# Sums of absolute weights: a third load slot, and absolute values written in place

### Which function is being tuned?

```python
def _quantize(W):
    gamma = jnp.mean(jnp.abs(W))
    return jnp.clip(jnp.round(W / (gamma + EPS)), -1.0, 1.0)
Wq1 = _quantize(W1)                       # W1: 4096 x 1024
Wq2 = _quantize(W2)                       # W2: 1024 x 4096
h = jax.nn.relu(jnp.einsum('bsd,fd->bsf', x, Wq1) + b1)
g = silu(jnp.einsum('bsf,df->bsd', h, Wq2) + b2)
...
h = dA_t * h + dBu_t                      # the Mamba recurrence, 2048 steps, 16 states,
                                          # 2048 channels, forwards and backwards
...
x = x + s * g
```

### What was edited?

The loads of the sums go round three slots; the third is the part of `arena` that holds rounded weights in the other phases. The absolute values are written over the loaded weights, as f32. In the rounding phases there are two slots as before. A list of finished units decides when a load is issued: as soon as the unit that had the slot is done. The third slot's first load for W2 waits in SyncE's queue for the last two stores of rounded W1, and the rounding of a weight matrix waits for the last sum.

```diff
@@ -144,7 +144,7 @@
         sY = sems("sY", 2)
         sBig = sems("sBig", 2)
         sSlab = sems("sSlab", 2)
-        sQi = sems("sQi", 2)
+        sQi = sems("sQi", 3)
         sQo = sems("sQo", 2)
         sEv = sems("sEv", 2)
         sG = sems("sG", 3)
@@ -874,28 +874,49 @@
                 [("w2", dm, q) for dm in range(NKD) for q in range(4)]
         slab_need = {}
 
-        def q_load(i):
-
-            if i >= 2 * len(units):
-                return
-            kind, k, h_ = units[i // 64 * 32 + i % 32]
-            dst = qin[:, (i % 2) * D:(i % 2 + 1) * D]
-            if kind == "w1":
-                src = dr["w1t_sl"][k][:, h_ * D:(h_ + 1) * D]
-            else:
-                dst = dst.rearrange("p (k f) -> p k f", k=8)
-                src = dr["w2t_sl"][8 * h_:8 * h_ + 8, :, k * P:(k + 1) * P].transpose([1, 0, 2])
-            b.wait("sync", q_a.get(i - 2))
-            t_qi[i] = b.dma("sync", sQi[i % 2], dst, src)
+
+
+        q_fin, q_next = set(), [0]
+
+        def q_slot(i):
+            return i % 32 % 3 if i // 32 % 2 == 0 else i % 2
+
+        def q_sl(i):
+            o = q_slot(i) * D
+            return (qin[:, o:o + D] if o < 2 * D else arena[:, 4096:6144].bitcast(F32))
+
+        q_prev = [max([h for h in range(i) if q_slot(h) == q_slot(i)], default=None)
+                  for i in range(4 * 32)]
+
+        def q_fill():
+
+            while q_next[0] < 2 * len(units):
+                i = q_next[0]
+                if q_prev[i] is not None and q_prev[i] not in q_fin:
+                    return
+                if q_slot(i) == 2 and i >= 64:
+                    if 31 not in t_qo:
+                        return
+                    b.wait("sync", t_qo[30], t_qo[31])
+                q_next[0] += 1
+                kind, k, h_ = units[i // 64 * 32 + i % 32]
+                dst = q_sl(i)
+                if kind == "w1":
+                    src = dr["w1t_sl"][k][:, h_ * D:(h_ + 1) * D]
+                else:
+                    dst = dst.rearrange("p (k f) -> p k f", k=8)
+                    src = dr["w2t_sl"][8 * h_:8 * h_ + 8, :, k * P:(k + 1) * P] \
+                        .transpose([1, 0, 2])
+                b.wait("sync", q_a[q_prev[i]] if q_prev[i] is not None else None)
+                t_qi[i] = b.dma("sync", sQi[q_slot(i)], dst, src)
 
         def gam_unit(w, m):
             i = 64 * w + m
-            b.wait("scalar", t_qi[i], q_a.get(i - 2), t_qo.get(32 * w + m - 2))
-            sl = qin[:, (i % 2) * D:(i % 2 + 1) * D]
-            q_a[i] = b.op("scalar", lambda e, o=qout[:, (i % 2) * D:(i % 2 + 1) * D], s=sl,
-                          a=gacc[:, 32 * w + m:32 * w + m + 1]:
-                          e.activation(out=o, in_=s, func=AF.Abs, accum_out=a), sA)
-            q_load(i + 2)
+            b.wait("scalar", t_qi[i])
+            q_a[i] = b.op("scalar", lambda e, s=q_sl(i), a=gacc[:, 32 * w + m:32 * w + m + 1]:
+                          e.activation(out=s, in_=s, func=AF.Abs, accum_out=a), sA)
+            q_fin.add(i)
+            q_fill()
 
         inv_rdy = {}
 
@@ -917,7 +938,7 @@
         def quant_a(m):
             i = m // 32 * 64 + 32 + m % 32
             w = m // 32
-            sl = qin[:, (i % 2) * D:(i % 2 + 1) * D]
+            sl = q_sl(i)
             b.wait("scalar", t_qi[i], inv_rdy[w])
             q_a[i] = b.op("scalar", lambda e: e.activation(out=sl, in_=sl, func=AF.Identity,
                           scale=gacc[:, 68 + w:69 + w], bias=cst[:, 1:2]), sA)
@@ -925,12 +946,11 @@
         def quant_b(m):
             i = m // 32 * 64 + 32 + m % 32
             kind, k, h_ = units[m]
-            sl = qin[:, (i % 2) * D:(i % 2 + 1) * D]
+            sl = q_sl(i)
             dst = qout[:, (i % 2) * D:(i % 2 + 1) * D]
-            b.wait("scalar", q_a[i], t_qo.get(m - 2))
+            b.wait("scalar", q_a[i], q_a[i // 64 * 64 + 31], t_qo.get(m - 2))
             q_a[i] = b.op("scalar", lambda e: e.activation(out=dst, in_=sl, func=AF.Sign,
                           bias=cst[:, 2:3]), sA)
-            q_load(i + 2)
             b.wait("sync", q_a[i])
             if kind == "w1":
                 d_, s_ = w1q[2 * h_:2 * h_ + 2, :, k, :].transpose([1, 0, 2]), \
@@ -1688,8 +1710,7 @@
             if s == NCH * NET - 3:
                 t_wdt[1] = wdt_load(1, dl_pe[NCH * NET - 1])
             if s == 0:
-                q_load(0)
-                q_load(1)
+                q_fill()
 
         GL = NSTEP * NG - 1
         c_mul(GL)
```

### What does the profiler show before the change?

One profiled execution on the slowest core, in us unless ns is written; L12 is line 12 of the kernel. 1 busy time (PEld: TensorE's weight loads), 2 busy tenths in 40 slices (PEclk: granted clock), 3 DMA queues, 4 the chain that ended last, 5 costly groups with the idle time before them and its releaser, 6 DMA issues.

```text
span 3220.4 us, 43721 instructions; the slowest of 8 cores (3195.6 to 3220.4 us)
## 1 busy us (share of the span) xinstructions
PE 2339.5 (73%) x11337; PEld 1041.7 (32%) x11556; DVE 3012.5 (94%) x2003; ACT 2504.1 (78%) x4237; POOL 2385.0 (74%) x1745
## 2 busy tenths in 40 slices
PE   5455777777766676777777777777777868777776
PEld 2222333333332223233333333333333333333332
DVE  4588888999989999999999999999999999999997
ACT  3467889989988999988887788878887777766672
POOL 1367777777767888788887777888788877767773
PEclk8666898999987878889999999899999989898997
DMA  8558967766765555632334333433234353745444
GB/s 188 167 115 173 185 149 176 166 156 173 181 164 146 142 147 148 178 103 85 95 103 118 91 94 88 125 101 84 87 92 127 89 145 104 201 116 175 133 123 134
DMA packets 394580, 431.95 MB, mean 134 GB/s; under 512 B 145376, under 2 KB 320224, under 8 KB 382816
## 3 DMA queue, kind: packets, MB, share of 16 engines
q1 hardware_dynamic: 370592, 393.84, 44.0%
q0 software_dynamic: 22736, 34.90, 7.7%
q10 hardware_dynamic: 1008, 0.40, 0.1%
HBM read 378.61 MB, written 76.81 MB: 141 GB/s over the span
## 4 chain that ended last, share of the span: by engine, by line
DVE 28%; issue 23%; PE 21%; ACT 18%; DMA 6%; POOL 2%; SPq 1%; DVEq 1%; ACTq 0%; another core or an unknown queue 0%; POOLq 0%
DVE hb L812 19%; ACT ps L757 6%; PE ps L410 5%; DVE hb L837 5%; PE ps L858 4%; PE ps L1066 3%; ACT hb L757 2%; PE ps L1152 2%; PE ps L690 1%; DMA arena<-w1t_sl 1%; DVE yb L867 1%; DMA wp_scr<-ev 1%; PE ps L460 1%; SPq L72 1%; POOL hb L722 1%
## 5 line engine op out<-in xcount | busy, mean ns | idle before, releaser
L722 POOL TENSOR_TENSOR hb<-du,Bsl 128x1024 bf16<-128x1024 bf16 x768 | 1630.6, 2126 | 330.4 <-DVE hb L837 224.5
L812 DVE TENSOR_TENSOR_SCAN hb<-ps,hb 128x1024 bf16<-128x1024 f32 x768 | 1715.8, 2273 | 45.4 <-ACT hcar L828 33.8
L757 ACT ACTIVATE ps<-delta,A_sb 128x512 f32<-128x512 bf16 x1536 | 991.3, 683 | 203.3 <-DVE hb L812 198.6
L858 PE MATMUL ps<-hb,ident 128*128 128x512 bf16 x1956 | 572.0, 423 | 559.2 <-DVE hb L837 416.1
L812 DVE TENSOR_TENSOR_SCAN hb<-hb,ps 128x1024 bf16<-128x1024 bf16 x256 | 581.0, 2270 | 38.3 <-PE ps L690 20.7
L738 POOL TENSOR_TENSOR hb<-hb,Csl 128x1024 bf16<-128x1024 bf16 x256 | 538.3, 2124 | 61.1 <-ACT hcar L828 56.3
L837 DVE TENSOR_TENSOR hb<-hb,Csl 128x2048 bf16<-128x2048 bf16 x384 | 522.4, 1360 | 29.2 <-ACT hcar L828 18.5
L410 PE MATMUL ps<-xn,win 128*128 128x512 bf16 x1883 | 513.1, 418 | 4.9 <-issue 1.8
L858 PEld LDWEIGHTS ps<-hb,ident 128*128 128x128 bf16 x2048 | 188.0, 102 | 801.2 <-issue 664.7
L757 ACT ACTIVATE hb<-delta,A_sb 128x512 bf16<-128x512 bf16 x512 | 331.8, 712 | 0.8 <-POOL delta L663 0.8
L1066 PE MATMUL ps<-xn,slab 128*128 128x512 bf16 x1000 | 276.5, 423 | 52.7 <-ACT big L1075 51.2
(11 more groups left out here) (103 smaller groups left out, 2465.2 us busy)
## 6 DMA issues: line engine op xcount, KB each, us to landing
win<-winq SPq DMA_DIRECT2D x208, 256.0 KB, 2.9
arena<-w1t_sl SPq DMA_DIRECT2D x64, 512.0 KB, 5.9
slab<-w1q SPq DMA_DIRECT2D x32, 1024.0 KB, 5.2
arena<-w2t_sl SPq DMA_DIRECT2D x64, 512.0 KB, 5.2
slab<-w2q SPq DMA_DIRECT2D x32, 1024.0 KB, 5.6
slab<-wp_scr SPq DMA_DIRECT2D x24, 1024.0 KB, 5.2
Csl<-bc_scr SPq DMA_DIRECT2D x32, 512.0 KB, 7.7
y_scr<-yb SPq DMA_DIRECT2D x128, 128.0 KB, 2.9
```

The source lines that it names most:

```text
L722: e.tensor_mul(out=o, in0=a1, in1=Bsl[:, (q % 5) * 2048 + h_ * 1024: (q % 5) * 2048 + (h_ + 1) * 1024] .rearrange("p (n t) -> p n t", n=2) ...
L757: e.activation(out=o, in_=d, func=AF.Exp, scale=a), sA)
L812: scan_v[pi] = b.op("vector", lambda e: e.tensor_tensor_scan(out=h, data0=d0, data1=d1, initial=0.0, op0=ALU.mult, op1=ALU.add), sV)
L858: e.matmul(out=bank(YB), lhsT=ident[:], rhs=r, start=False, stop=sp), sPE if n == GN - 1 else None)
```

### What were the times without the change?

| what | before |
|---|---|
| time, median of 3 runs (range) | 3221.96 us (3218.96 to 3228.36) |
| the profiled execution: time, span of its slowest core | 3222.3 us, 3220.4 us |
| busy share of the span: VectorE, ScalarE, GpSimd, TensorE | 94%, 78%, 74%, 73% |
| 170 to 290 us: VectorE, ScalarE busy; DMA share | 99.78 us, 85.41 us; 0.69 |
| 290 to 410 us: VectorE, ScalarE busy; DMA share | 102.02 us, 93.68 us; 0.88 |
| 895 to 1020 us: VectorE, ScalarE busy; DMA share | 111.05 us, 108.81 us; 0.71 |
| first and last start of a sum of absolute values | 172.8 us, 1016.0 us |
| weight load (512 KB), median from issue to landing | W1 5.9 us, W2 5.2 us |

### Did it help?

The edit saved 0.88% of the run time.

The changed kernel took 3196.71 us (median; 3185.14 us at best) where the kernel before took 3221.76 us. The ratio is 0.9912, with a 95% interval of 0.9887 to 0.9938: 0.9% faster.

A forecast was written before the change was run, and what follows sets the result against it. VectorE's scans, held up by ScalarE waiting for weight loads, were taken to set the pace in the first sums. From 3222 us, minus 28 us gain plus 4 us for f32 writes: 3198 us, range 3174 to 3217 us.

The forecast's parts named there:

- The main cause: Sums of absolute weights of W1/W2: third slot issues loads one unit earlier, so most ScalarE waits go; some 28 us won.
- The share of 60%: Part of VectorE's possible win in the sums, 34.8 us (W1) and about 12 us (W2), counted as gain: some 28 us.
- three reasons: Why not all is counted: one queue also waiting for other things; shorter stretch asks more of DMA; some waits not load-bound.
- The cost of writing f32: Absolute values in the sums: at most 0.18 us for 64 units, 11 us of ScalarE, 4 us put on the path.
- The way to the other side: Queue's wait for last two rounded stores and early loads delay VectorE's scans; near 3235 us; slower given 0.06.

### Why was the prediction right?

The time was forecast at 3198 us and measured at 3196.71 us.

**The main cause, as forecast: loads for the sums go out earlier, so ScalarE no longer stands in front of them, and VectorE no longer behind ScalarE.** ScalarE's idle time before the sums fell from 37.9 to 2.3 us in the sums of W1 and from 13.8 to 3.6 us in those of W2 (means of the eight cores; 1.7 us of the 13.8 were for stores of rounded W1, for which SyncE's queue waits now), VectorE's waits on ScalarE by 24.2 and 8.2 us, and the two stretches became 22.8 and 7.9 us shorter. With the third slot taken back and all the rest left in, the kernel took as long as before (1.0021 of it, 0.9999 to 1.0044); with the slot in the sums of W1 alone it took 0.9947 of before, in those of W2 alone 0.9970.

**Sharper than forecast: the space alone gives nothing, the place in the queue counts.** The prediction said that the slot lets a load be issued one unit earlier, and held it against the gain that the loads still stand in one queue that also waits for other things. That queue is the point. A kernel with the third slot whose loads kept their old place in SyncE's queue took 1.0010 of the time before (0.9998 to 1.0022): from 170 to 420 us the queue then waited 151.2 us for the cast loads of `win` (loads by GpSimd's queue whose results SyncE's queue stores as `winq`), where it had waited 108.4 us for these and 50.0 us for the sums, and the loads of the sums stood behind that wait. In the changed kernel the queue waits as long for the casts (154.1 us), but the load that was late has gone out ahead of them. An earlier place without the third slot, or the stores of `winq` moved out of the loads' way, was not tried. The Trainium skill, "DMA: Bandwidth & Descriptors", section "Rules for kernel authors", says to issue a DMA early and to wait on its semaphore late. The runs agree, with 0.9912 of the time for the load one unit earlier in the queue and 1.0010 for its old place, and add that early means ahead of the queue's other waits. The same page of the Trainium skill, section "Issuing engines are not separate DMA queues", says that starting DMAs from several engines only saves the time of issuing them. No run here put these loads on another queue.

**The share of 60%.** The forecast took 60%, 28 us, of what it saw to win on one core: 34.8 us of VectorE's waits on ScalarE in the sums of W1, and about 12 us in those of W2, which is ScalarE's idle time there (VectorE's waits of that stretch were 8.1 + 7.1 = 15.2 us). The stretches gave 22.8 + 7.9 = 30.7 us. The share was a guess; of its three reasons the runs show this. The one queue mattered, as told. Not all of VectorE's waits are behind a load: with the sums' loads left out, it still waited 4.4 and 6.6 us on ScalarE, and the stretches were 8.6 and 2.4 us shorter still than the changed kernel's. And a weight load of W1 did take longer, 7.8 us from issue to landing where it took 6.3 us before (medians, 170 to 420 us, slowest core), but with the slot and the old place in the queue it took 6.8 us in a stretch that had not become shorter, so the shorter stretch is not the only reason, and the others are not shown.

**The cost of writing f32: wrong.** 4 us were charged for the output type, from the rounding instruction's 1232 ns with f32 output. The absolute value with f32 output took 1046 ns, 6 ns less than with bf16 output. Type of output was not what makes the rounding instruction longer. That one also reads its scale and bias from tiles; the sign instruction of the rounding, which reads only its bias from one, took 1136 ns with bf16 output:

```profile
L952 ACT ACTIVATE arena<-arena,cst 128x1024 bf16<-128x1024 f32 x64 | 72.7, 1136 | 0.0
```

Steps of 90 and 94 ns for one and two such operands would fit the three rows, but no run changed one of them alone.

**How close it came is partly luck.** Without the 4 us and with the gain as measured the sum is 3221.8 - 30.7 = 3191 us, the 3191.4 us given under the result. The gain taken 2.7 us too small and the 4 us charged for nothing put the forecast 6.7 us above this, and the median of all executions lies 5.3 us above it for a reason that the forecast did not treat.

**The way to the other side: seen, without effect.** The prediction named a way to lose the gain: SyncE's queue waits for the last two stores of rounded W1 ahead of the third slot's first load of W2, and holds back what VectorE's scans need. The queue did stand there, once, for 6.6 us. The sums of W2 became 7.9 us shorter all the same, and the rounding before them took 403.1 us where it took 402.4 us.

### What carries over to other kernels?

When an engine in program order waits for a load, look at what stood ahead of that load in its issuing queue, not only at whether its buffer was free: here a further buffer alone gave nothing, and it paid once it let the load be queued ahead of an entry that waits for something else. A queue's total waits don't show this (151.2 us for the casts without a gain, 154.1 us with it); the order of its entries does. Price such a change by the waits of the engine that sets the pace in that stretch: VectorE's waits on ScalarE fell by 32.4 us and the time of the stretches by 30.7 us, while ScalarE's own idle time fell by 45.8 us. Measure between landmarks of the work, not in windows of fixed time. Don't take the cost of an output type from another instruction that differs in more than the type.

### What did the runs show of the hardware?

An activation of 128x1024 f32 with an accumulated sum took 1046 ns with f32 output over its input and 1052 ns with bf16 output elsewhere: twice the bytes written made no difference that these rows show.
